# T5 attention with 64-wide tiles in pairs, a new order of the units, and one form of softmax for all of them

**Profile.** How to read it: one execution, slowest core, us unless ns; L and a number is a source line. 1 busy time by engine, 2 the same in 40 slices (tenths; PEclk the granted TensorE clock), 3 DMA queues, 4 the chain that set the end, 5 groups by cost and what they waited for, 6 DMA issues and landing times.

```text
span 278.3 us, 7150 instructions; the slowest of 8 cores (277.6 to 278.3 us)
## 1 busy us (share of the span) xinstructions
PE 264.0 (95%) x2626; PEld 232.3 (83%) x2626; DVE 113.6 (41%) x299; ACT 96.5 (35%) x307; POOL 62.4 (22%) x85
## 2 busy tenths in 40 slices
PE   7899999999998999999999999989999988989894
PEld 7887986998697999998879986989999975779773
DVE  2327439433864240221683358452120134722431
ACT  2234135523471350141283228333321241153420
POOL 7302214211331050331151215003330502000210
PEclk9999999999999999999999999999999999999999
DMA  6998999998536279799541965052840000000000
GB/s 143 276 286 209 234 261 275 365 330 255 172 88 179 79 197 226 238 268 298 152 158 25 287 192 173 14 167 47 252 158 4 0 0 2 2 2 0 4 0 17
DMA packets 26081, 41.99 MB, mean 151 GB/s; under 512 B 11872, under 2 KB 18208, under 8 KB 26048
## 3 DMA queue, kind: packets, MB, share of 16 engines
q1 hardware_dynamic: 25904, 41.34, 51.5%
q10 hardware_dynamic: 144, 0.20, 0.2%
HBM read 41.43 MB, written 0.10 MB: 149 GB/s over the span
## 4 chain that ended last, share of the span: by engine, by line
PE 88%; DVE 3%; DMA 3%; issue 2%; ACT 1%; SPq 0%; POOLq 0%; DVEq 0%; ACTq 0%
PE bank L1223 86%; DMA ring<-in_weights 3%; PE bank L1427 2%; DVE bias L1152 1%; POOLq L144 0%; DVE xn L897 0%; ACT rstd L624 0%; DVE chosen L1199 0%; ACT rstd L626 0%; DVE big L1213 0%; DVE chosen_sum L1203 0%; DVE cw_wide L1205 0%; PE bank L1580 0%; PE bank L1658 0%; ACT big L831 0%
## 5 line engine op out<-in xcount | busy, mean ns | idle before, releaser
L1223 PE MATMUL bank<-big,ring 128*128 128x130 f32 (+1 forms) x640 | 66.5, 280 | 0.4 <-DVE big L1213 0.2
L1223 PEld LDWEIGHTS bank<-big,ring 128*128 128x128 f32 (+1 forms) x640 | 59.9, 170 | 5.4 <-issue 3.7
L1223 PE MATMUL bank<-mean_of 128*128 128x128 f32 x224 | 34.0, 296 | 1.6 <-DVE mean_half L859 1.6
L1223 PE MATMUL bank<-xn,ring 128*128 128x130 f32 (+1 forms) x384 | 35.2, 278 | 0.0
L1223 PEld LDWEIGHTS bank<-xn,ring 128*128 128x128 f32 (+1 forms) x384 | 33.4, 189 | 1.0
L1223 PEld LDWEIGHTS bank<-mean_of 128*128 128x128 f32 x224 | 29.6, 205 | 5.2 <-issue 5.1
L593 POOL TENSOR_TENSOR big<-big 128x390 f32<-128x390 f32 x16 | 17.6, 1119 | 60.7 <-ACT big L784 31.8
L1113 DVE TENSOR_TENSOR big<-big 128x390 f32<-128x390 f32 x16 | 12.1, 769 | 42.5 <-ACT big L784 35.7
L1223 PE MATMUL bank<-ug,ring 128*128 128x130 f32 (+1 forms) x288 | 28.7, 282 | 0.5 <-DVE ug L981 0.5
L1223 PEld LDWEIGHTS bank<-ug,ring 128*128 128x128 f32 (+1 forms) x288 | 25.7, 189 | 2.4 <-issue 1.5
L784 ACT ACTIVATE big<-bank 128x390 f32<-128x390 f32 x32 | 13.7, 503 | 36.5 <-PE bank L1223 36.5
(11 more groups left out here) (197 smaller groups left out, 332.5 us busy)
## 6 DMA issues: line engine op xcount, KB each, us to landing
ring<-in_weights SPq DMA_DIRECT2D x55, 576.0 KB, 6.4
ring<-in_weights SPq DMA_DIRECT2D x16, 384.0 KB, 6.7
ring<-in_weights SPq DMA_DIRECT2D x1, 480.0 KB, 7.1
ring<-in_weights SPq DMA_DIRECT2D x1, 292.0 KB, 2.9
cst<-in_consts SPq DMA_DIRECT2D x1, 225.0 KB, 4.5
big<-in_patches ACTq DMA_DIRECT2D x1, 192.0 KB, 4.0
big<-in_patches SPq DMA_DIRECT2D x1, 192.0 KB, 3.8
ring<-in_weights SPq DMA_DIRECT2D x4, 48.0 KB, 5.6
```

The lines of the kernel that those rows point to most:

```text
L1223: return pe.matmul(dst, lhs, rhs, start=start, stop=stop)
```

**Timings so far.**

| what | before |
| --- | --- |
| time, median of 3 runs | 281.28 us (280.63 to 282.84) |
| the profiled execution's own time | 279.87 us |
| its span on the slowest core | 278.3 us |
| TensorE matmuls busy | 264.0 us, 95% of the span |
| VectorE busy | 113.6 us, 41% |
| ScalarE busy | 96.5 us, 35% |
| GpSimd busy | 62.4 us, 22% |
| TensorE on the chain that ended last | 88% |
| granted TensorE clock of the cores | 0.998 to 1.000 of full speed |

**Task.**

```python
for i in range(L):                                   # L = 4, 12 heads of 64
    nx = t5_layer_norm(h, ln1[i])
    q = (nx @ attn_q[i]).reshape(b, s, H, DK)
    k = (nx @ attn_k[i]).reshape(b, s, H, DK)
    v = (nx @ attn_v[i]).reshape(b, s, H, DK)
    scores = jnp.einsum('bqhd,bkhd->bhqk', q, k) + bias
    attn = jax.nn.softmax(scores, axis=-1)
    ctx = jnp.einsum('bhqk,bkhd->bqhd', attn, v).reshape(b, s, H * DK)
    h = h + ctx @ attn_o[i]
...
```

**Modification.** Scores and contexts: two matmuls of 64 rows, or 64 output partitions, and 65 columns take the place of one of 128 by 130; `kz` needs no zeros, and VectorE fills it with one instruction per half in place of two. Each context is then copied whole by one engine (units 0 and 2 VectorE, 1 and 3 ScalarE), where each was shared by both. Softmax: all four units have the subtraction on GpSimd, the exponential in one instruction and the sums on VectorE; the last unit is divided by VectorE, the others by GpSimd. All values are copied by ScalarE and all transposed weights by VectorE. Order: the key projections' first part moves ahead of the squares, the column moments behind the projections, scores 2 and 3 behind the values of image 0; banks change to suit. `keep_warm` has 4 matmuls a layer (9 before). Two memsets of layer 0 are gone. The bias table's columns are sorted by head parity.

```diff
@@ GpSimd, in each layer
                 subtracted(0)
-                subtracted(2)
-                for u in range(4):
+                subtracted(1)
+                for u in range(2):
                     normalised(u)
+                    subtracted(u + 2)
+                normalised(2)
@@ ScalarE, in each layer
             def exp(layer, u):
 
                 h, i = UNITS[u]
-                if i == 0:
-                    wait(act, p_sub, layer, h + 1)
-                    act.activation(P[:, h, i, :], P[:, h, i, :], ACT.Exp).then_inc(p_exp.sem, 1)
-                    return
-                wait(act, p_max, layer, u + 1)
-                for x in range(HB):
-                    k, p = h * HB + x, P[:, h, i, x * N:(x + 1) * N]
-                    last = act.activation(p, p, ACT.Exp, bias=mx[:, i, k:k + 1], accum_out=sm[:, i, k:k + 1])
-                last.then_inc(p_exp.sem, 1)
+                wait(act, p_sub, layer, u + 1)
+                act.activation(P[:, h, i, :], P[:, h, i, :], ACT.Exp).then_inc(p_exp.sem, 1)
...
+                queries(0)
+                if layer:
+                    column_root(layer, eps6)
                 else:
-                    act.wait_ge(c_mem, 5)
...
+                    column_root(0, eps56, scale=1.0 + EPS6)
+                queries(1)
+                exp(layer, 0)
+                exp(layer, 1)
...
+                values(0, 0)
+                values(1, 0)
+                exp(layer, 2)
+                exp(layer, 3)
                 values(0, 1)
-                values(1, 0)
-                wait(act, pt_full, layer, 3)
-                act.activation(PT[0:N, 1, 0, :], bank[0:N, 2, 0:HB * N], ACT.Copy).then_inc(pt_act.sem, 1)
                 values(1, 1)
@@ VectorE, in each layer
-                    src = bank[:, 2 + h, 0:FH * T].rearrange("p (j i n) -> p j i n", j=FH, i=IMAGES)
-                    for s in range(2):
-                        r = slice(s * DK, (s + 1) * DK)
-                        x = rstd[r, :].rearrange("p (i n) -> p i n", i=IMAGES).unsqueeze(1).broadcast_to([DK, FH, IMAGES, N])
-                        last = dve.tensor_tensor(kz[r, h * FH:(h + 1) * FH, :, s * N:(s + 1) * N], src[r], x, ALU.mult)
-                    last.then_inc(k_ev.sem, 1)
+                    src = bank[:, 6 + h, 0:FH * T].rearrange("p (j i n) -> p j i n", j=FH, i=IMAGES)
+                    x = rstd.rearrange("p (i n) -> p i n", i=IMAGES).unsqueeze(1).broadcast_to([128, FH, IMAGES, N])
+                    dve.tensor_tensor(kz[:, h * FH:(h + 1) * FH, :, 0:N], src, x, ALU.mult).then_inc(k_ev.sem, 1)
...
+                p = P[:, h, i, :].rearrange("p (h k) -> p h k", h=HB)
+                step(dve.reduce_sum(s, p, AX.X))
+                if u < 3:
+                    dve.reciprocal(s, s).then_inc(p_inv.sem, 1)
+                    return
+                step(dve.reciprocal(s, s))
+                dve.tensor_tensor(p, p, s.unsqueeze(2).broadcast_to([N, HB, N]), ALU.mult).then_inc(p_last.sem, 1)
...
-                for u in range(3):
+                for u in range(2):
                     biased(layer, u)
                     largest(layer, u)
                 inverse(layer, 0)
+                biased(layer, 2)
+                largest(layer, 2)
+                inverse(layer, 1)
                 biased(layer, 3)
                 largest(layer, 3)
-                inverse(layer, 1)
-                wait(dve, v_full, layer, 1)
-                dve.tensor_scalar(v[0:N, 0, 0:HB * DK], bank[0:N, VBANK[0][0], 0:HB * DK], rcol[:, 0:1], None,
-                                  ALU.mult).then_inc(v_dve.sem, 1)
+                transposed(0)
                 inverse(layer, 2)
-                transposed(0)
                 transposed(1)
                 inverse(layer, 3)
                 contexts(0)
-                contexts(1)
+                transposed(2)
                 transposed(3)
                 contexts(2)
-                contexts(3)
@@ TensorE, in each layer
-                    k = (h * FH + j) * 2 * DK
-                    last = mm(bank[:, 4 + u, j * 2 * N:(j + 1) * 2 * N], v[:, i, k:k + 2 * DK],
-                              PT[:, h, i, j * 2 * N:(j + 1) * 2 * N], True, True)
+                    for s in range(2):
+                        k = ((h * FH + j) * 2 + s) * DK
+                        last = mm(bank[s * DK:(s + 1) * DK, VBANK[h][i], j * N:(j + 1) * N], v[0:N, i, k:k + DK],
+                                  PT[0:N, h, i, (s * FH + j) * N:(s * FH + j + 1) * N], True, True)
...
                 for s in range(2):
-                    project0(wq, ug, s, s)
-                squares(layer, 0)
-                column_moments(layer)
...
                 for s in range(2):
-                    project0(wk, ug, 2 + s, s)
-                project1_both(wk, ug, 2, k_full)
-                project1_both(wq, ug, 0, q_full)
+                    project0(wk, ug, 6 + s, s)
+                squares(layer, 0)
+                project1_both(wk, ug, 6, k_full)
+                project1_both(wq, ug, 4, q_full)
+                column_moments(layer)
...
+                def scores(u):
...
+                    for j in range(FH):
+                        for s in range(2):
+                            r = slice(s * DK, (s + 1) * DK)
+                            last = mm(bank[0:N, SBANK[u] + s, j * N:(j + 1) * N], qT[r, h * FH + j, i * N:(i + 1) * N],
+                                      kz[r, h * FH + j, i, 0:N], True, True)
+                    last.then_inc(s_full.sem, 1)
+
+                scores(0)
+                scores(1)
                 values0(0, 0)
...
+                wait(pe, q_ev, layer, 2)
                 values0(1, 0)
...
+                values1(0)
+                scores(2)
+                scores(3)
                 values0(0, 1)
                 values0(1, 1)
-                values1(0)
+                transposed(layer, 0)
                 values1(1)
 
-                wait(pe, p_add, layer, 2)
-                keep_warm(4, 1)
-                transposed(layer, 0)
-                keep_warm(3, 1)
-                for u in range(3):
-                    transposed(layer, u + 1)
-                    if u == 0:
-                        wait(pe, p_add, layer, 3)
-                        keep_warm(2, 2)
-                    contexts(layer, u)
+                keep_warm(1, 1)
+                transposed(layer, 1)
+                contexts(layer, 0)
+                wait(pe, p_add, layer, 4)
+                keep_warm(2, 2)
+                transposed(layer, 2)
+                contexts(layer, 1)
+                keep_warm(1, 3)
+                transposed(layer, 3)
+                contexts(layer, 2)
```

More of the change, by code:

```diff
@@ L336, in vit_tower @@
         k_full, k_ev = count("k_full", 2), count("k_ev", 2)
-        v_full, v_dve, v_act = count("v_full", 4), count("v_dve"), count("v_act", 3)
+        v_full, v_act = count("v_full", 4), count("v_act", 4)
         s_full = count("s_full", 4)
         p_add = count("p_add", 4)
-        p_max, p_sub = count("p_max", 4), count("p_sub", 2)
+        p_max, p_sub = count("p_max", 4), count("p_sub", 4)
         p_exp = count("p_exp", 4)
[L342 to L345, removed]
+        p_inv = count("p_inv", 3)
+        p_nrm, p_last = count("p_nrm", 3), count("p_last")
+        pt_full, pt_dve = count("pt_full", 4), count("pt_dve", 4)
+        c_full, c_act, c_dve = count("c_full", 4), count("c_act", 2), count("c_dve", 2)
         f_up = count("f_up", 2)
@@ L382, in chunks, with chunks_of @@
             return x[:, 0:n * T].rearrange("p (j t) -> p j t", j=n)
+        def chunks_of(x):
+            return x[:, 0:FH * N].rearrange("p (j n) -> p j n", j=FH)
         UNITS = [(h, i) for h in range(2) for i in range(IMAGES)]
-        VBANK = ((4, 5), (6, 7))
-        PT_DONE = ((pt_dve, 1), (pt_dve, 2), (pt_act, 1), (pt_dve, 3))
-        V_DONE = ((v_dve, 1), (v_act, 1), (v_act, 2), (v_act, 3))
+        VBANK = ((4, 6), (5, 7))
+        SBANK = (0, 2, 0, 2)
+        V_DONE = (1, 3, 2, 4)
         PAIRS = [(g, i, half) for g in range(NG) for i in range(IMAGES) for half in range(2)]
@@ L549, in _ @@
             for layer in range(LAYERS):
[L550 to L556, removed]
                 if layer:
@@ L659, in column_root @@
                 wait(act, n_ms, layer, 2)
-                inverse_root(rcol[:, :], bank[0:N, 5, 0:IMAGES], eps[0:N], n_rc, scale=scale)
+                inverse_root(rcol[:, :], bank[0:N, 2, 0:IMAGES], eps[0:N], n_rc, scale=scale)
             def ln_block(k):
@@ L667, in ln_block @@
                 if k == 1:
-                    inverse_root(rstd[:, :], bank[:, 7, 0:T], eps56, n_rs, scale=1.0 + EPS6)
-                    column_root(0, eps56, scale=1.0 + EPS6)
-                inverse_root(ln_rstd[:, :], bank[:, 7, 0:T], eps5, l_rs)
+                    inverse_root(rstd[:, :], bank[:, 3, 0:T], eps56, n_rs, scale=1.0 + EPS6)
```

(124 more changed lines are left out.)

**After the run.** Change in run time: +4.0%.

The changed kernel takes 293.44 us (median of 4 runs, 290.46 to 293.71), the kernel before 281.29 us in the same comparison. The ratio is 1.040, with a 95% interval from 1.032 to 1.048: slower by 4%, 12 us. In three executions further down (311.10 and 315.64 us of one kernel, 321.64 us of another) one die ran at a lower clock than in all the other executions, and the ratios leave them out, while the medians contain them.

The account below looks back on a forecast made before the run. TensorE's work falls, so the chain through VectorE was to set the end of each T5 attention layer; a gain of 0.1 to 0.4 us in four layers, about 1 us, gave 280.2 us, range 276.5 to 284.0.

Parts of the forecast that it names:

- 1.2 us of filler goes too: TensorE in each T5 attention layer: 1.2 us of keep_warm filler saved, besides 2 us a layer from shorter scores and contexts.
- The way to the other side: T5 layers: VectorE takes 1 us a layer more through uncounted handoffs, TensorE waits, 285 us; slower by over 1% had 0.15.
- the third transposed copy: End of VectorE's softmax chain: 11.2 us of work and 0.5 us waiting from the first bias step at 69.6, ending at 81.3.
- the rest of the layer: After that copy, contexts, output halves and last copy at TensorE's pace; output projection's second half begins near 83.6, before 83.7.
- the gain of 0.1 to 0.4: Each of four T5 attention layers gets 0.1 to 0.4 us shorter, about 1 us in all.
- The key copies: VectorE ahead of the softmax: two key copies in place of four give back 1.1 of 2.30 us.
- the first bias step: Start of VectorE's softmax chain: 0.8 us of the key copies' 1.1 us expected to reach it.
- 0.035 to 0.04 expected: TensorE's scores as paired 64-row tiles of 65 columns: 0.035 to 0.04 us a pass, where 0.119 before.
- the sum over the layers: T5 attention: 0.1 to 0.4 us gained in each of four layers, about 1 us together.

**Why the prediction was wrong.**

The prediction was 280.2 us, between 276.5 and 284.0, with 0.53 on no change and 0.15 on slower. The kernel took 293.44 us.

The step that failed is the one that took the filler as work to be saved: "1.2 us of filler goes too" stood in the sum as a gain for TensorE, and the clock, 1.00 in the T5 attention before, was carried over to the kernel after without a price. The changed kernel lacks five of the nine `keep_warm` matmuls in each layer, and in the profiled execution its cores ran at a mean granted clock of 0.941 to 0.976. With five put back, and all the rest of the change kept, they ran at 0.998 to 1.000 and the kernel took 281.20 us. The fallen clock is the main cause, and it accounts for all of the 12.2 us lost.

It isn't the filler by itself. The old kernel with the same small filler, 4 a layer, kept 0.994 or more and took 280.47 us; with narrow contexts and the full filler it kept 0.993 or more and took 279.97 us. With both the lowest core fell to 0.946 to 0.952 and it took 288.91 us, in the old order. The smaller filler opens a wait of TensorE for GpSimd's division of the softmax, 0.65 us in the second layer. With wide contexts behind it no core lost its clock there, with narrow ones four of eight did. So the change takes away from TensorE twice in the same few microseconds, filler and matmul time (a unit's contexts took 0.50 us in place of about 0.7), and in the old order only the two together let the clock fall. Whether the narrow contexts count through that time or in another way, no run separates, and the changed kernel with wide tiles and the small filler wasn't run. The trace of the changed kernel shows the moment, in the third layer of one core: two waits of 0.55 and 0.53 us for the division, then 1.2 GHz in place of 2.4, and the half clock covers the rest of the contexts and the output projection, where TensorE is busy all the time and every pass counts (six passes of the output projection 1.67 us, 0.91 at full clock in the layer before).

The way to the other side that the prediction named, 1 us a layer through handoffs around VectorE and 285 us, didn't happen. In a layer at full clock the third transposed copy ended 18.3 us after the instruction that scales the layer's input (81.34 - 63.01), where the prediction has 81.3 - 62.35 = 18.95: VectorE's chain up to that copy was shorter than counted, not longer. But the rest of the layer took 3.98 us (81.34 to 85.32), where the forecast leaves 3.1 to 3.4 (22.44 less the gain of 0.1 to 0.4 and less 18.95): TensorE was still at filler and the last transposes when the copy ended, and began the contexts that use it at 81.59.

At full clock the mechanism was nearly right up to that copy. VectorE became the engine that TensorE waits for, by way of GpSimd: TensorE stood idle for 0.51 and 0.53 us until a division was done, and GpSimd had waited 0.28 and 0.39 us for VectorE's reciprocals. The key copies fell from 2.30 to 1.03 us; the first bias step came 7.02 us after the start of the second layer, 8.06 before, so 1.04 us earlier where 0.8 was expected; that layer took 22.31 us, 22.44 before, a gain of 0.13 us inside the 0.1 to 0.4 that was expected. That is in part luck, since the shorter way to the third copy and the longer rest cancel but for this. Scores ran at 0.042 us a pass, 0.035 to 0.04 expected. And the sum over the layers didn't come: with the clock held by nine fillers the four layers' attention took, from the scaling of a layer's input to the same step behind the output projection, on core 7, 22.40, 22.51, 22.29 and 22.15 us, where they took 22.08, 22.44, 22.09 and 22.45 before, 0.3 us more in all (0.2 us in the mean of the eight cores). In the first layer one reason shows: there the bias steps started only 0.38 us earlier, since the key copies stand in VectorE's queue behind an instruction that waits for a second inverse root of ScalarE, and the squares that feed it had moved back. The second and third layer lost 0.07 and 0.20 us and the fourth gained 0.30. Some 0.1 us a layer goes with the place of the filler, for with ten, of which one and not two stood at the last of the three places, the second and third layer took 22.40 and 22.20 us on the same core. The rest wasn't traced further.

The Trainium skill, in "TensorE: Matmul & The Clock Gate", Part 1, says that the throttled state is the default, that activity releases it, and gives this clock gate two states, 1.2 and 2.4 GHz. The traces agree on the two levels, with 1.00 and 0.50 and nothing steady in between. The Trainium skill, in "TensorE: Matmul & The Clock Gate", section "A second HAM failure mode: psum-queue depth-cycling", tells of a kernel in which TensorE idles so often for a very short time between groups of matmuls that its clock swings between these two. The traces agree that short idle times can stand ahead of a fall, 0.55 and 0.53 us here, but 0.51 and 0.53 us a layer earlier on the same core had no fall behind them.

**What to carry to other kernels.**

Filler matmuls aren't work to be saved. Where a profile shows them in a chain that waits, ask what they hold up, and price their removal at the other clock level: here five matmuls a layer without use, 10 passes of 0.12 us, kept 12 us in the changed kernel and nothing that can be seen in the old one. Whoever makes TensorE's useful work shorter in a stretch that waits for other engines has to look at the granted clock by core and stretch first, and may have to add filler rather than remove it; and the parts of such a change should be timed one by one, since two that are each harmless (less filler 280.47 us, narrow contexts 279.97 us) cost 8 us together (288.91 us). Of the kernels measured, the old one with narrow contexts and its full filler had the lowest time, 0.996 of the kernel before (0.994 to 0.999).

**What the runs showed of the hardware.**

That the clock can fall behind waits this short was not expected: the two of TensorE ahead of the fall on core 4 of the changed kernel were 0.55 and 0.53 us. They don't settle it by themselves: in the layer before, the same core waited 0.51 and 0.53 us and kept 1.00, and the old kernel with less filler and wide contexts waited 0.65 us on core 7 and kept it. Nor was it expected that cores with the same program differ so much, 283.3 to 291.7 us in one execution: three cores kept their clock through the first two of the four layers, two lost it in all four, and the slowest sets the time. What decides which core loses it in which layer stays open. Once the clock has fallen, it stays at half for some microseconds through work in which TensorE is busy almost without a break, as from 53 to 60 us and from 83 to 95 us on core 6 (7.00 of 7.00 and 11.48 of 12.00 us busy, at 0.51 and 0.57).
